# Own keys first at the end of a fused block's prelude, and two banks in turn for the rounded rows

## The chip, the cores and the metric

The kernel runs on one core of a Trainium2 chip. The metric is the device time of one execution in microseconds (us). The core's engines run programs of their own and meet only at semaphores: TensorE (PE in the profile, PEld for its weight loads), VectorE (DVE), ScalarE (ACT), GpSimd (POOL) and SyncE (SP, which issues most DMAs). A wait stops everything that stands behind it in the order of its engine.

## The reference

Four residual steps on x of 4 batches x 256 rows x 256 columns; every step reads the layer-normed x.

```python
x = x + tanh(g_xattn[0]) * L0_xattn(layernorm(x), ctx, mask)   # one head, keys and values are ctx
x = x + tanh(g_ffn[0])   * L0_ffn(layernorm(x), w1, w2, w3)    # rows rounded to 8 bit steps, weights to -1, 0, 1
x = x + tanh(g_xattn[1]) * L1_xattn(layernorm(x), ctx, ...)    # 16 query heads, 4 key heads, RMS norm, rotary
x = x + tanh(g_ffn[1])   * L1_ffn(layernorm(x), gate, ...)     # 32 experts, 6 of them for a row, and a shared one

def L0_ffn(x, w1, w2, w3):
    h = silu(bitlinear(x, w1)) * bitlinear(x, w3)              # 256 -> 704 columns
    return bitlinear(h, w2)                                    # 704 -> 256; bitlinear rounds rows and weights

def L1_xattn(x, ctx, ...):
    q, k, v = x @ wq, x @ wk, x @ wv                           # "own" keys and values
    k_ctx, v_ctx = ctx @ wk_ctx, ctx @ wv_ctx
    q, k, k_ctx = rms_norm of each; rotary on q and k
    out = softmax(q @ [k_ctx, k].T / sqrt(128) + causal) @ [v_ctx, v]
    return out @ wo
```

## The kernel before, in words

Rows are worked on in tiles of 128 (t = 0 to 7, two for a batch). The order of every engine is written out by hand, each wait by name. What comes before the loop over the batches is the prelude: the first attention and the whole first feed-forward for all tiles, and, for batch 0, the keys, values and the first queries of the second attention. Then `attention(b, range(8), True, True)` runs for three batches in a loop, each with 8 steps (one for a group of 4 query heads and a row tile) that also prepare the next batch; a last one without a next, and the experts.

Where the second attention and the experts need full precision, a float32 operand is split into a high part (ScalarE rounds it while copying) and a rest (VectorE subtracts, `rest`, L1545), and TensorE makes three products (`mm3`, L892 to L894).

Start of the feed-forward: VectorE rounds the rows (`whole_rows`, tensor xq), TensorE turns them for each batch into a PSUM bank (`turn_whole_rows`, L959; bank list XQ), ScalarE copies them to xqT (L668), and TensorE makes the up products of tile t (`up`, L971) into banks 0 to 2 or 3 to 5, in turn. The loop over tiles then has, for each: ScalarE's silu (`silu0`, L686), VectorE's product and scales (`hidden`, L1475), ScalarE's rounding (L695, L706), TensorE's turn of the hidden tile (`turn_hidden`, L983), ScalarE's copy (`move_hqT`, L678 and L679), TensorE's `down` (L992) and VectorE's sum into X (`add_ffn`, L1485). xq lies in the room that sil takes later. ScalarE also makes the high parts of wq, chunk by chunk (`high_chunk`, L637); it loads its silu table with a one-element activation behind the second copy (L671).

End of the prelude: rows 0 and 1 of the sum are normalised and turned (lnB). The own keys of batch 0, tiles 2 and 3, come from `first_key` (L907): product, raw copy on ScalarE (`key_raw`), squares (`key_square`), their sums on VectorE (`first_key_sum`, L1490), the rotary step (`first_turned`, L1519 to L1524); POOL makes the scales (`key_scales`, L500 to L504), VectorE multiplies (`norm_key`, L1684), TensorE turns the keys of a head (`turn_keys`, L1166), ScalarE and VectorE split them (KT). The own values are copied as high parts (`value_high`) and rests (`value_low`, L1456). `attention(-1, range(5, 8), False, True)` is the last part of the prelude: it makes the first queries (`query`, into bank 6), their raw copy (L802) and squares (L806), POOL's rotary products (L524 to L527), VectorE's sum (L1708), the turn (`turn_query`, L1188), the split (QT), the next query, and the scores; rows 2 to 7 are normalised and turned meanwhile (`norm_power(2, 8, 6)` on POOL, `normalise_rest`, `turn_rows`).

Before the change VectorE takes at the end, in this order:

```python
first_key_sum(2); first_turned(2); add_ffn(6); stats(5); value_low(2, 2)
first_key_sum(3); first_turned(3); value_low(3, 3); add_ffn(7)
stats(6); stats(7); variances(2, 8)
# attention(-1): step 5: square sum of the query, norm_key(2), norm_key(3)
#                step 6: sum of the query, rests of keys 0 and 1, rest of the query, normalise_rest, ...
```

TensorE takes: keys 2 and 3, down(6), turn of hidden tile 7, values 2 and 3, down(7), the first query (which waits for the third value rest), the turns of key heads 0 and 1, the turn of the query, the second query, the turns of key heads 2 and 3, rows 2 and 3, the scores.

Of the kernel before, what the change touches and what calls it, by code (L numbers as in the profile page):

```python
# [8 lines left out]
P = 128  # L9
B, L, D = 4, 256, 256  # L10
T = B * L // P
# [7 lines left out]
NH, NG, DH = 16, 4, 128  # L19
# [22 lines left out]
def build(nc, x, ctx_in, ctxT_in, mask, g_xattn, g_ffn, w1T, w3T, w2T, wq, wk, wv, wo, wkc, wvc,  # L42
          q_norm_w, k_norm_w, gateT, experts, cos, sin, out):
    with ExitStack() as es:
# [156 lines left out]
        xq = over("xq", [P, T, D], pa_at + 2 * 2816 + 3072 + 4096 + 2816 + 3072, BF16)  # L201
        hid = lay("hid", [P, 2, HID])
        wsum, wmean, wnorm, wscale = [lay(name, [P, 3]) for name in ("wsum", "wmean", "wnorm", "wscale")]
        tgw = lay("tgw", [P, 1])
# [144 lines left out]
        XQ = (7, 6, 5, 7)  # L349
# [93 lines left out]
        def _(pool):  # L443
# [73 lines left out]
            def attention(b, js, old, new):  # L517
                for j in js:
                    u = UB * b + j
                    if j + 2 < UB and old or j + 2 >= UB and new:  # L520

                        s2, t = (j + 2) % 4, j % 2
                        pool.wait_ge(q_moved, u + 3)
                        nc.gpsimd.tensor_tensor(heads(qf[:, :]), heads(qraw[:, :]), bc(CW[:, 0, t, :], REP), ALU.mult)  # L524
                        q, q2 = heads(qraw[:, :]), heads(qt2[:, :])
                        nc.gpsimd.tensor_tensor(q2[:, :, 0:h], q[:, :, h:DH], bc(SW[:, 0, t, 0:h], REP, h), ALU.mult)
                        nc.gpsimd.tensor_tensor(q2[:, :, h:DH], q[:, :, 0:h], bc(SW[:, 0, t, h:DH], REP, h), ALU.mult).then_inc(qt_done, 1)  # L527
                        if j == UB - 2 and not old:
                            norm_power(2, 8, 6)
# [20 lines left out]
                    if j + 2 < UB and old or j + 2 >= UB and new:  # L550
                        pool.wait_ge(qss_done, u + 3)
                        link(nc.gpsimd.tensor_tensor(qve[:, s2, :], qss[:, s2, :], numbers[:, 1:2].to_broadcast([P, REP]), ALU.add), qve_ready, u + 3)
                        nc.gpsimd.tensor_tensor(qsc[:, s2, :], qve[:, s2, :], minus_half[:, 0:REP], ALU.pow).then_inc(qsc_ready, 1)
                    if j == 2 and not new:
                        norm_power(0, 6, 7)
# [49 lines left out]
        def _(act):  # L605
# [60 lines left out]
            for b in range(B):  # L666
                act.wait_ge(xqT_done, b + 1)
                nc.scalar.activation(xqT[:, :, b * L:(b + 1) * L],  # L668
                                     ps[:, XQ[b], 0:L].bitcast(BF16).rearrange("p (k l) -> p k l", k=KD), ACT.Copy).then_inc(xqT_moved, 1)
                if b == 1:  # L670
                    nc.scalar.activation(magic[:, 1:2], magic[:, 0:1], ACT.Silu)  # L671
            high_chunk(3)
# [14 lines left out]

            act.wait_ge(dq_ready, 1)
            silu0(0)
            for t in range(T):  # L690
# [18 lines left out]
            move_hqT(T - 1)  # L709
# [3 lines left out]
            value_high(2, 2)  # L713
            key_square(3)
            value_high(3, 3)

            def attention(b, js, old, new):
# [26 lines left out]
                for j in js:  # L744
# [53 lines left out]
                    if s3:  # L798
                        act.wait_ge(q_done, u + 4)
                        if old or j > UB - 3:  # L800
                            act.wait_ge(qt_done, u + 3)
                        nc.scalar.activation(qraw[:, :], ps[:, 6, :], ACT.Copy).then_inc(q_moved, 1)  # L802
                        act.wait_ge(q_moved, u + 4)
                        if old or j > UB - 3:
                            act.wait_ge(qss_done, u + 3)
                        nc.scalar.activation(qsq[:, :], qraw[:, :], ACT.Square).then_inc(q_sq, 1)  # L806
                    if j == UB - 1 and not old:
                        move_lnT(B + 3, 2, 7)
# [78 lines left out]
        def _(pe):  # L887
# [61 lines left out]
            def turn_whole_rows(b):  # L949
                if b == 0:  # L950
                    pe.wait_ge(x1_done, T)
                if b == 3:
                    pe.wait_ge(xqT_moved, 1)
# [49 lines left out]
            pe.wait_ge(xqT_moved, B)  # L1003
            pe.wait_ge(v_lo, 2)
            up(1)
            for t in range(T + 1):
                if t + 2 < T:
                    up(t + 2)
                if t:
# [8 lines left out]
                    if t == 8:  # L1018
                        first_key(2, lnB, 2, 2)
                        pe.wait_ge(hid_done, 8)  # L1020
                        first_key(3, lnB, 2, 3)
                    down(t - 1)
# [107 lines left out]
            def attention(b, js, old, new):  # L1130
# [38 lines left out]
                def query(j):  # L1169
# [3 lines left out]
                    if j == (UB + 2 if old else UB) and new:  # L1173
                        pe.wait_ge(v_lo, 4 * bn + 3)
                    else:
                        pe.wait_ge(qT_lo, u)
# [66 lines left out]
                for j in js:  # L1243
# [38 lines left out]
                    if ending and j == 7:  # L1282
                        pe.wait_ge(w_split, 1)
                        up1(0, 0, 0, first=True)
                    if s3:
                        query(j + 3)
                    if j == UB - 2 and new:
                        turn_keys(2, NG)
# [35 lines left out]
        def _(v):  # L1324
# [207 lines left out]
            value_low(2, 2)  # L1532
            first_key_sum(3)
            first_turned(3)
            value_low(3, 3)
            add_ffn(T - 1)
            v.wait_ge(x2_done, T)
            stats(T - 2)
            chain(stats(T - 1))
            variances(2, 8)  # L1540

# [80 lines left out]
            def attention(b, js, old, new):  # L1622
# [119 lines left out]
                for j in js:  # L1742
# [60 lines left out]
                    if j == UB - 3 and not old:  # L1803
                        norm_key(2)
                        norm_key(3)
                    if j == UB - 2 and new:
                        keys_rest(2, NG)
# [116 lines left out]
```

## Time and profile before

| | us |
|---|---|
| median of 3 runs | 813.84 (813.52 to 814.15) |
| the profiled execution | 814.27 |
| its span | 812.5 |
| busy: TensorE | 738.4 (91%) |
| busy: VectorE | 573.1 (71%) |
| busy: ScalarE | 438.1 (54%) |
| busy: GpSimd | 311.0 (38%) |

The page cuts the span into 40 slices of 20.3 us and gives a digit for each, the busy share in tenths; PEclk is the clock that TensorE was granted, in tenths of full speed (2.4 GHz):

```profile
PE   3956758999899998999989999899999999999997
DVE  4979565679856788577896887776666666566665
ACT  2678444766657666566675665544434343333332
POOL 4135645459745687456874666300000000000000
PEclk9969868999999999999999999999999999999999
```

The prelude takes about the first seven slices, the second attention the slices to the middle, the experts the rest. A busy share is an average over different stages; what ends a stage is read from the chain of waits and the timeline.

### The profile page before, as it was taken

The page shows a single profiled execution, that of the slowest core. Times are in us where ns is not written, and L with a number is a line of the kernel's source. Part 1 is how long each engine was busy: PE and PEld are TensorE (multiplying, and loading weights), DVE is VectorE, ACT ScalarE, POOL GpSimd, SP SyncE. Part 2 cuts the span into 40 slices and gives each one's busy share as a digit, 9 for nine tenths or more (in the row PEclk, how much of TensorE's full clock was granted, in tenths as well). Part 3 has the DMA queues.
Part 4 walks back from the last instruction along what each step waited for, and adds up shares of the span by engine and source line. Part 5 has one row for each costly group of instructions (what it writes and reads, how often), then busy time and mean ns, then how long its engine had stood idle before and what let it go on. Part 6 is the DMA issues. An engine that isn't in the chain of part 4 may idle for free.

```text
span 812.5 us, 12057 instructions
## 1 busy us (share of the span) xinstructions
PE 738.4 (91%) x3764; PEld 581.2 (72%) x3764; DVE 573.1 (71%) x1111; ACT 438.1 (54%) x840; POOL 311.0 (38%) x368
## 2 busy tenths in 40 slices
PE   3956758999899998999989999899999999999997
PEld 3624347777667776678776777777888888888886
DVE  4979565679856788577896887776666666566665
ACT  2678444766657666566675665544434343333332
POOL 4135645459745687456874666300000000000000
PEclk9969868999999999999999999999999999999999
DMA  7800000000000000000001000125333333333321
GB/s 265 335 0 2 13 1 1 1 1 2 1 14 0 0 0 0 13 0 0 0 0 39 1 1 1 40 69 162 94 121 114 121 96 116 117 118 101 107 80 53
DMA packets 24942, 44.65 MB, mean 55 GB/s; under 512 B 2704, under 2 KB 9680, under 8 KB 24656
## 3 DMA queue, kind: packets, MB, share of 16 engines
q1 hardware_dynamic: 23376, 43.72, 16.6%
q10 hardware_dynamic: 1536, 0.56, 0.3%
q8 instruction: 15, 0.25, 0.1%
q14 instruction: 15, 0.12, 0.1%
HBM read 43.09 MB, written 1.18 MB: 54 GB/s over the span
## 4 chain that ended last, share of the span: by engine, by line
PE 66%; DVE 21%; ACT 5%; issue 5%; DMA 1%; DVEq 0%; SPq 0%; ACTq 0%
PE ps L892 14%; PE ps L894 13%; PE ps L893 13%; PE ps L1083 4%; PE ps L1085 4%; PE ps L1084 4%; DVE nmx L1629 3%; PE ps L1212 3%; PE ps L1142 3%; PE ps L1154 3%; DVE paT_lo L1545 3%; PE ps L1188 2%; DVE qf L1708 1%; DMA X<-in_x 1%; ACT pa L729 1%
## 5 line engine op out<-in xcount | busy, mean ns | idle before, releaser
L892 PE MATMUL ps<-lnT_hi,W_hi 128*128 128x512 f32 x272 | 106.0, 390 | 0.0
L562 POOL TENSOR_TENSOR pa<-pa,rin 128x384 f32<-128x384 f32 (+1 forms) x64 | 61.0, 953 | 117.6 <-DVE rin L1647 117.5
L893 PE MATMUL ps<-lnT_lo,W_hi 128*128 128x512 f32 x272 | 105.8, 389 | 0.0
L894 PE MATMUL ps<-lnT_hi,W_lo 128*128 128x512 f32 x272 | 105.8, 389 | 0.0
L836 ACT ACTIVATE aT_hi<-aT 128x512 fp32r<-128x512 f32 x68 | 43.0, 632 | 109.5 <-DVE aT L1572 109.4
L723 ACT ACTIVATE paT_hi<-ps 128x512 fp32r<-128x512 f32 x112 | 62.9, 597 | 67.6 <-PE ps L1212 67.4
L729 ACT ACTIVATE pa<-ps,nbq,qsc 128x384 f32<-128x384 f32 (+1 forms) x128 | 91.9, 730 | 5.7 <-DVE nbq L1636 5.7
L1545 DVE TENSOR_TENSOR paT_lo<-ps,paT_hi 128x512 fp32r<-128x512 f32 x112 | 73.3, 680 | 18.1 <-ACT paT_hi L723 18.1
L1545 DVE TENSOR_TENSOR aT_lo<-aT,aT_hi 128x512 fp32r<-128x512 f32 x68 | 47.1, 693 | 47.2 <-ACT aT_hi L836 47.2
L1831 DVE TENSOR_TENSOR hT<-hT,cb 128x512 f32<-128x512 f32 x64 | 44.3, 692 | 41.1 <-ACT hT L830 38.2
L1212 PE MATMUL ps<-identf,pa 128*128 128x128 f32 x448 | 62.8, 277 | 10.9 <-DVE paT_lo L1545 10.4
L830 ACT ACTIVATE hT<-ps 128x512 f32<-128x512 f32 x68 | 40.7, 598 | 57.1 <-PE ps L894 57.1
L1629 DVE TENSOR_REDUCE nmx<-ps 128x2 f32<-128x768 f32 (+1 forms) x64 | 69.2, 1081 | 2.0 <-PE ps L1203 1.6
L1212 PEld LDWEIGHTS ps<-identf,pa 128*128 128x128 f32 x448 | 48.7, 141 | 22.9 <-DVE paT_lo L1545 15.3
L894 PEld LDWEIGHTS ps<-lnT_hi,W_lo 128*128 128x128 f32 x272 | 51.1, 188 | 10.7
L893 PEld LDWEIGHTS ps<-lnT_lo,W_hi 128*128 128x128 f32 x272 | 51.1, 188 | 10.5
L892 PEld LDWEIGHTS ps<-lnT_hi,W_hi 128*128 128x128 f32 x272 | 51.0, 188 | 10.5
L1083 PE MATMUL ps<-aT_hi,W_hi 128*128 128x512 f32 x136 | 53.3, 392 | 1.1 <-DVE aT_lo L1545 1.1
L524 POOL TENSOR_TENSOR qf<-qraw,CW 128x512 f32<-128x512 f32 x32 | 41.3, 1289 | 30.8 <-ACT qraw L802 30.7
L1572 DVE TENSOR_TENSOR aT<-hT,ps 128x512 f32<-128x512 f32 x68 | 46.7, 687 | 8.8 <-PE ps L894 1.8
L1084 PE MATMUL ps<-aT_lo,W_hi 128*128 128x512 f32 x136 | 52.9, 389 | 0.0
L1085 PE MATMUL ps<-aT_hi,W_lo 128*128 128x512 f32 x136 | 52.9, 389 | 0.0
(259 smaller groups left out, 1853.6 us busy)
## 6 DMA issues: line engine op xcount, KB each, us to landing
cb<-c_rows SPq DMA_DIRECT2D x64, 256.0 KB, 3.5
kst<-in_experts SPq DMA_DIRECT2D x34, 384.0 KB, 3.0
wq_raw<-in_wq SPq DMA_DIRECT2D x1, 2048.0 KB, 13.0
wo_raw<-in_wo SPq DMA_DIRECT2D x1, 2048.0 KB, 19.4
X<-in_x SPq DMA_DIRECT2D x4, 256.0 KB, 4.7
ctxT<-in_ctxT_in SPq DMA_DIRECT2D x1, 1024.0 KB, 11.8
ctx_sb<-in_ctx_in SPq DMA_DIRECT2D x1, 1024.0 KB, 13.7
out_dram<-X SPq DMA_DIRECT2D x4, 256.0 KB, 2.5
```

Of the source, the lines that this page charges most:

```text
L562: nc.gpsimd.tensor_tensor(pa[:, s, i, 0:n], pa[:, s, i, 0:n], rin[:, s, i:i + 1].to_broadcast([P, n]), ALU.mult).then_inc(pn_done, 1)
L723: nc.scalar.activation(paT[0][:, k, :], ps[:, 4 + tp_index(0, j, k, new) % 2, :], ACT.Copy).then_inc(tp_hi, 1)
L729: nc.scalar.activation(pa[:, s, i, 0:n], ps[:, i, 0:n], ACT.Exp, bias=nbq[:, s, i:i + 1], scale=qsc[:, j % 4, i:i + 1], accum_out=esum[:, ...
L892: mm(out, lhs[0], rhs[0], start=start, stop=False)
L893: mm(out, lhs[0], rhs[1], start=False, stop=False)
L894: return mm(out, lhs[1], rhs[0], start=False, stop=stop)
L1083: mm(o, hi, x_hi, start=start, stop=False, skip_group_check=True)
L1084: mm(o, hi, x_lo, start=False, stop=False, skip_group_check=True)
L1085: last = mm(o, lo, x_hi, start=False, stop=stop, skip_group_check=True)
L1212: last = tr(ps[:, 4 + tp_index(0, j, k, new) % 2, i * P:(i + 1) * P], pa[:, j % 2, i, k * P:(k + 1) * P], identf[:, :])
L1545: return nc.vector.tensor_tensor(parts[1], src, parts[0].bitcast(F32), ALU.subtract)
L1629: nc.vector.tensor_reduce(nmx[:, s, at], ps[:, at, 0:n], AX.X, ALU.max, negate=True).then_inc(nmx_done, 1)
```

## The change

The banks of the turned rows become (7, 6, 7, 6), each waiting for the copy two before; xq gets its own room; ScalarE takes the third and fourth copy behind the first silu and the fourth high part of wq ahead of it; up(1) no longer waits for all copies, up(2) does. At the end of the prelude every engine's order is changed: ScalarE copies key 3 ahead of the last hidden tile and both value high parts behind the first query's square; TensorE makes the first query behind the turn of hidden tile 7, then values 2 and 3 and down(7), and turns key heads 2 and 3 ahead of the second query; VectorE takes both value rests, the sum of tile 7, the statistics and variances behind the query's square sum, around the two key scalings; POOL's power of the variances goes behind the query's scale. The first query no longer waits for a value rest. The number of operations stays the same.

```diff
@@ -198,9 +198,9 @@
         hq = lay("hq", [P, 2, HID], BF16, 2)
         hqT = lay("hqT", [P, 2, HC, P], BF16, 2)
         sil = lay("sil", [P, 2, HID])
-        xq = over("xq", [P, T, D], pa_at + 2 * 2816 + 3072 + 4096 + 2816 + 3072, BF16)
         hid = lay("hid", [P, 2, HID])
         wsum, wmean, wnorm, wscale = [lay(name, [P, 3]) for name in ("wsum", "wmean", "wnorm", "wscale")]
+        xq = lay("xq", [P, T, D], BF16, 2)
         tgw = lay("tgw", [P, 1])
         magic = lay("magic", [P, 3])
         valid = lay("valid", [P, B])
@@ -346,7 +346,7 @@
                 return [w[:, :, c * 512:(c + 1) * 512] for w in parts[0]]
             return [w[:, 4 * (c - 4):4 * (c - 3), :] for w in parts[1]]
 
-        XQ = (7, 6, 5, 7)
+        XQ = (7, 6, 7, 6)
         SIDES = (((0, 512, 0), (512, HID, 512)), ((0, 320, 704), (320, HID, 1024)))
         UB = 2 * NG
         N = (E + NSH) // 2
@@ -525,8 +525,6 @@
                         q, q2 = heads(qraw[:, :]), heads(qt2[:, :])
                         nc.gpsimd.tensor_tensor(q2[:, :, 0:h], q[:, :, h:DH], bc(SW[:, 0, t, 0:h], REP, h), ALU.mult)
                         nc.gpsimd.tensor_tensor(q2[:, :, h:DH], q[:, :, 0:h], bc(SW[:, 0, t, h:DH], REP, h), ALU.mult).then_inc(qt_done, 1)
-                        if j == UB - 2 and not old:
-                            norm_power(2, 8, 6)
 
                     if j == UB - 3 and not old:
                         pool.wait_ge(k_ssq, 4)
@@ -551,6 +549,8 @@
                         pool.wait_ge(qss_done, u + 3)
                         link(nc.gpsimd.tensor_tensor(qve[:, s2, :], qss[:, s2, :], numbers[:, 1:2].to_broadcast([P, REP]), ALU.add), qve_ready, u + 3)
                         nc.gpsimd.tensor_tensor(qsc[:, s2, :], qve[:, s2, :], minus_half[:, 0:REP], ALU.pow).then_inc(qsc_ready, 1)
+                        if j == UB - 2 and not old:
+                            norm_power(2, 8, 6)
                     if j == 2 and not new:
                         norm_power(0, 6, 7)
                     if j + 1 < UB and old or j + 1 >= UB and new:
@@ -663,13 +663,10 @@
                     nc.scalar.activation(XN[:, t, :], XN[:, t, :], ACT.Identity, bias=magic[:, 0:1], scale=qs[:, t:t + 1]).then_inc(x_round, 1)
                 value_high(half, 3 + half)
             high_chunk(2)
-            for b in range(B):
+            def move_xqT(b):
                 act.wait_ge(xqT_done, b + 1)
                 nc.scalar.activation(xqT[:, :, b * L:(b + 1) * L],
                                      ps[:, XQ[b], 0:L].bitcast(BF16).rearrange("p (k l) -> p k l", k=KD), ACT.Copy).then_inc(xqT_moved, 1)
-                if b == 1:
-                    nc.scalar.activation(magic[:, 1:2], magic[:, 0:1], ACT.Silu)
-            high_chunk(3)
 
             def move_hqT(t):
                 s = t % 2
@@ -685,8 +682,14 @@
                     act.wait_ge(hid_done, t - 1)
                 nc.scalar.activation(sil[:, t % 2, :], psf[:, at:at + HID], ACT.Silu, scale=dq1[:, t:t + 1]).then_inc(sil_done, 1)
 
+            move_xqT(0)
+            move_xqT(1)
+            nc.scalar.activation(magic[:, 1:2], magic[:, 0:1], ACT.Silu)
+            high_chunk(3)
             act.wait_ge(dq_ready, 1)
             silu0(0)
+            move_xqT(2)
+            move_xqT(3)
             for t in range(T):
                 s = t % 2
                 if t + 1 < T:
@@ -706,13 +709,11 @@
                 nc.scalar.activation(hq[:, s, :], hid[:, s, :], ACT.Identity, bias=magic[:, 2:3]).then_inc(hq_done, 1)
                 if t in (1, 2):
                     key_square(t - 1)
-            move_hqT(T - 1)
             key_raw(2, 0)
             key_square(2)
             key_raw(3, 1)
-            value_high(2, 2)
+            move_hqT(T - 1)
             key_square(3)
-            value_high(3, 3)
 
             def attention(b, js, old, new):
                 bn = b + 1
@@ -804,6 +805,9 @@
                         if old or j > UB - 3:
                             act.wait_ge(qss_done, u + 3)
                         nc.scalar.activation(qsq[:, :], qraw[:, :], ACT.Square).then_inc(q_sq, 1)
+                    if j == UB - 3 and not old:
+                        value_high(2, 2)
+                        value_high(3, 3)
                     if j == UB - 1 and not old:
                         move_lnT(B + 3, 2, 7)
                     if j == 1 and old and new:
@@ -949,8 +953,8 @@
             def turn_whole_rows(b):
                 if b == 0:
                     pe.wait_ge(x1_done, T)
-                if b == 3:
-                    pe.wait_ge(xqT_moved, 1)
+                if b >= 2:
+                    pe.wait_ge(xqT_moved, b - 1)
                 for i in range(2):
                     t = 2 * b + i
                     pe.wait_ge(xq_done, t + 1)
@@ -1000,9 +1004,9 @@
             up(0)
             turn_whole_rows(2)
             turn_whole_rows(3)
-            pe.wait_ge(xqT_moved, B)
             pe.wait_ge(v_lo, 2)
             up(1)
+            pe.wait_ge(xqT_moved, B)
             for t in range(T + 1):
                 if t + 2 < T:
                     up(t + 2)
@@ -1015,11 +1019,8 @@
                         pe.wait_ge(hid_done, 7)
                         first_key(2, lnB, 0, 0)
                         first_key(3, lnB, 0, 1)
-                    if t == 8:
-                        first_key(2, lnB, 2, 2)
-                        pe.wait_ge(hid_done, 8)
-                        first_key(3, lnB, 2, 3)
-                    down(t - 1)
+                    if t < T:
+                        down(t - 1)
 
             pe.wait_ge(wqo_split, 4)
             pe.wait_ge(gate_split, 1)
@@ -1170,8 +1171,10 @@
                     u, t, g = UB * b + j, j % 2, j % UB // 2
                     if j == UB:
                         pe.wait_ge(lnB_done, bn + 1)
-                    if j == (UB + 2 if old else UB) and new:
+                    if j == UB + 2 and old and new:
                         pe.wait_ge(v_lo, 4 * bn + 3)
+                    elif j == UB and not old:
+                        pass
                     else:
                         pe.wait_ge(qT_lo, u)
                     for k in range(KD):
@@ -1282,9 +1285,19 @@
                     if ending and j == 7:
                         pe.wait_ge(w_split, 1)
                         up1(0, 0, 0, first=True)
+                    if j == UB - 2 and not old:
+                        turn_keys(2, NG)
+                    if j == UB - 3 and not old:
+                        pe.wait_ge(hqT_moved, T)
+                        pe.wait_ge(lnB_done, 1)
                     if s3:
                         query(j + 3)
-                    if j == UB - 2 and new:
+                    if j == UB - 3 and not old:
+                        first_key(2, lnB, 2, 2)
+                        pe.wait_ge(hid_done, 8)
+                        first_key(3, lnB, 2, 3)
+                        down(T - 1)
+                    if j == UB - 2 and old and new:
                         turn_keys(2, NG)
                     if j >= UB - 2 and not old:
                         if j == UB - 2:
@@ -1529,16 +1542,8 @@
             first_turned(2)
             add_ffn(T - 2)
             stats(T - 3)
-            value_low(2, 2)
             first_key_sum(3)
             first_turned(3)
-            value_low(3, 3)
-            add_ffn(T - 1)
-            v.wait_ge(x2_done, T)
-            stats(T - 2)
-            chain(stats(T - 1))
-            variances(2, 8)
-
             nc.vector.memset(csum[:, :], 0.0).then_inc(x3_done, 1)
             def rest(parts, src):
 
@@ -1801,8 +1806,15 @@
                         v.wait_ge(q_sq, u + 4)
                         nc.vector.tensor_reduce(qss[:, (j + 3) % 4, :], heads(qsq[:, :]), AX.X, ALU.add).then_inc(qss_done, 1)
                     if j == UB - 3 and not old:
+                        value_low(2, 2)
                         norm_key(2)
                         norm_key(3)
+                        value_low(3, 3)
+                        add_ffn(T - 1)
+                        stats(T - 2)
+                        v.wait_ge(x2_done, T)
+                        chain(stats(T - 1))
+                        variances(2, 8)
                     if j == UB - 2 and new:
                         keys_rest(2, NG)
                     if j >= UB - 2 and not old:
```

## Rows read from the trace of the kernel before

**Rows 1.** Stretches: length, busy us of PE, PEld, DVE, ACT, POOL; clock, DMA

```profile
44.00:57.60 13.60, 8.51 (x38) 4.64 (x39) 9.56 (x26) 9.70 (x16) 7.56 (x3) 0.50 0.00 1
...
97.59:99.24 1.65, 1.61 (x6) 1.02 (x6) 1.61 (x4) 0.00 (x1) 0.97 (x3) 1.00 0.00 0
...
102.00:112.20 10.20, 6.04 (x21) 4.96 (x22) 5.97 (x17) 2.05 (x4) 4.45 (x6) 0.50 0.01 2
112.20:119.10 6.90, 4.31 (x31) 3.58 (x29) 5.10 (x10) 5.13 (x10) 3.94 (x5) 0.99 0.00 0
...
125.90:132.70 6.80, 4.22 (x29) 3.02 (x27) 5.30 (x8) 3.00 (x7) 2.19 (x4) 1.00 0.00 0
```

**Rows 2.** Timeline, feed-forward start: start, us, engine, line, operation, tiles, [idle]

```profile
50.40 0.20 ACT L671 ACTIVATE magic<-magic 128x1 f32<-128x1 f32 x1
50.40 1.38 PE L971 MATMUL ps<-w3q,xqT 128*128 128x320 bf16 x4
...
51.58 1.06 PE L959 MATMUL ps<-identb,xq 128*128 128x128 bf16 x8
...
52.24 1.08 ACT L668 ACTIVATE xqT<-ps 128x512 bf16<-128x512 bf16 x2 [1.65 <-PE ps L959]
53.22 1.06 ACT L637 ACTIVATE wq_hi<-wq_raw 128x1024 fp32r<-128x1024 f32 x1
...
53.38 1.36 PE L971 MATMUL ps<-w1q,xqT 128*128 128x512 bf16 x4 [0.75 <-ACT xqT L668]
...
54.16 0.85 ACT L686 ACTIVATE sil<-ps,dq 128x704 f32<-128x704 f32 x1
...
54.53 1.38 PE L971 MATMUL ps<-w3q,xqT 128*128 128x320 bf16 x4
55.05 0.89 DVE L1475 TENSOR_TENSOR hid<-ps,sil 128x704 f32<-128x704 f32 x1 [3.87 <-ACT sil L686]
...
57.71 0.89 DVE L1475 TENSOR_TENSOR hid<-ps,sil 128x704 f32<-128x704 f32 x1
```

**Rows 3.** Chain of waits, prelude end: start, us, engine, tile, line

```profile
84.07 5.75 PE ps L907 x8
...
93.32 0.69 DVE kss L1490
...
97.44 0.59 DVE kss L1490
...
103.40 1.30 DVE kst L1684 x2
104.75 1.97 PE ps L1166 x8
...
108.23 0.70 DVE QT_lo L1545
108.98 0.80 PE ps L892
...
111.48 0.44 PE ps L894
```

**Rows 4.** Timeline at the prelude's end, single durations

```profile
91.08 3.70 PE L907 MATMUL ps<-kvw,lnB 128*128 128x512 f32 x8
...
91.78 0.26 ACT L679 ACTIVATE hqT<-ps 64x128 bf16<-64x128 bf16 x1
...
98.85 2.09 POOL L504 TENSOR_TENSOR krs<-kve,minus_half 128x8 f32<-128x8 f32 x1
...
102.52 0.36 DVE L1348 TENSOR_SCALAR ve<-mv 128x6 f32<-128x6 f32 x1
...
102.82 0.72 POOL L527 TENSOR_TENSOR qt<-qraw,SW 128x256 f32<-128x256 f32 x1
...
107.38 0.69 DVE L1545 TENSOR_TENSOR KT_lo<-ps,KT_hi 128x512 fp32r<-128x512 f32 x1 [0.16 <-ACT KT_hi L762]
```

**Rows 5.** Line of the key scalings: ns min, median, max; first, last start

```profile
L1684 DVE TENSOR_TENSOR kst<-kst,krs x4: 680/686/1195, 103.4 to 208.1; 128x512 f32<-128x512 f32 x4
```

## The prediction

> **What bounds the kernel now.** I read the page first: its slices show the granted clock of TensorE below full speed only between the third and the seventh slice, which is the time between the first attention's end and the loop over the batches. There no engine is full, so the question is which wait ends last. The chain of waits over that stretch answers it, and the timeline gives the durations; the stretches cut at the clock's changes say what TensorE ran at.
>
> Two places stand out. At the start of the feed-forward the two last copies of turned rows (L668) and the fourth high part of wq (L637) stand on ScalarE between the first up product, which ends at 51.78, and its silu at 54.16 [rows 2]. The silu has its inputs 2.4 us before it starts, because ScalarE works in program order.
>
> At the end of the prelude the chain goes from the two own key products (end 89.82) over ScalarE to the sum of key tile 2 at 93.32, then stays on VectorE up to the scaled keys of 103.40, and only then reaches the key turns at 104.75, the split query at 108.23 and the second query at 108.98 [rows 3]. TensorE's keys were done 14 us before their turning. In between VectorE works off, in order, both key tiles, both value rests, the last two feed-forward sums, statistics and variances. While it does, TensorE runs dry and its clock falls to the low level (0.50, 1.2 GHz) for 102.0 to 112.2 [rows 1]. Whatever reaches the second query earlier moves all that follows, since from there a loop runs whose steps wait only for each other.
>
> **The start of the feed-forward.** The bank list (7, 6, 7, 6) frees bank 5, into which up(1) writes, so up(1) no longer waits for all four copies; and xq gets room of its own instead of that of sil, so silu0(0) may run before the rows 4 to 7 are turned. New order on ScalarE: copies 0 and 1, the small silu, high part 3, silu0(0), copies 2 and 3.
>
> The high part takes 1.06 and can start at 50.40 + 0.20 = 50.60, when the small silu ends [rows 2]. So it ends at 51.7, under up(0), which ends at 50.40 + 1.38 = 51.78. silu0(0) then runs 51.82 to 52.67 (0.85) and hid(0) starts at 52.7 instead of 55.05: 2.3 us. This isn't all kept. TensorE turns rows until 51.58 + 1.06 = 52.64, and up(1) takes 53.38 to 54.53 + 1.38 = 55.91, that is 2.53, at the low clock [rows 1, 2]. Started at 52.64 instead of 53.38 it ends at 55.17; silu0(1) (0.85) ends at 56.05, hid(1) starts at 56.1 instead of 57.71: 1.6 us. VectorE's chain of hid(0) (55.05 to 57.71, 2.66) would be through at 55.4 and is not what is late. The two copies (1.08) lie at 52.7 to 53.8, while ScalarE waits for up(1) anyway; up(2), which now waits for them, starts after up(1) at 55.17. From hid(1) on the eight tiles are paced by ScalarE and VectorE themselves, so the shift stays. I take 1.6; the bounds are 1.0 (a later tile held by something that didn't move) and 2.3 (TensorE back at the high clock within up(1), so that hid(0)'s 2.3 count).
>
> **The end of the prelude**, in the times of before; the 1.6 comes off afterwards. ScalarE now takes key tile 3 raw before it moves the last turned hidden tile. The products are at 89.82, the move ends as before at 91.78 + 0.26 = 92.04, the square, about half of the 1.28 that raw copy and square take between 92.04 and 93.32, at 92.7 [rows 3, 4]. So the sum of key 3 starts at 92.75 instead of 97.44, if VectorE is free: key 2 gets its raw copy and square at its own product's end, half way through the 5.75, so by 88.3; summing and turning it is under 3 us by what key 3 takes inside 97.44 to 102.88, and the add of tile 6 ends by about 92.5.
>
> From there VectorE's order sets the pace. What stood in 97.44 to 102.52 + 0.36 = 102.88 (sum and turning of key 3, a value rest, the last sum, statistics, variances) is 5.44 and all of it still stands ahead of the query's add. Added ahead of it: the other value rest 0.69, the query's square sum 0.69, both key scalings 1.30; then the add 0.69, two key rests 1.38, the query's rest 0.70 (one rest is 0.69, and the sum of 0.69 at 93.32 and the add are of the same size) [rows 3, 4]. Together 5.44 + 0.69 + 0.69 + 1.30 + 0.69 + 1.38 + 0.70 = 10.9, and 0.3 for hand-offs: the query's rest ends at 92.75 + 11.2 = 103.95 instead of 108.23 + 0.70 = 108.93. That is 5.0 us.
>
> What must be there in time for that sum:
> - POOL's key scales. Before, they ended 98.85 + 2.09 = 100.94, that is 2.9 after the key sum's end; now 93.4 + 2.9 = 96.3, and VectorE asks at about 97.0. POOL's wo split ends before both. Then POOL turns the query, as before 102.82 + 0.72 - 100.94 = 2.6: ready 98.9, asked for at 101.2. The variance power now stands behind the query's scale on POOL; it comes some 1 us before VectorE's rows 2 and 3 want it, and those stand behind the query's rest, off this path.
> - TensorE's first query, free of the value wait, starts at 92.1 when the hidden tile is moved; then the value products (3.70), then down(7). The query ran at the high clock, with TensorE busy 1.61 of 1.65 [rows 1]. That is 92.1 + 1.6 + 3.7 = 97.4 for the second value tile, and VectorE takes its rest at 98.3, after ScalarE's 0.6. This cover is the thinnest, 0.3 us, and holds only at the high clock.
> - The turns of keys 2 and 3, moved ahead of the second query, fit between the first query's turn and its rest; they cost TensorE 1.3 to 2.0 that it idles now. Behind the second query the chain is ScalarE's and VectorE's as before, so I give their removal from there nothing.
> - SP's load of batch 1's context waits for the value products, 2.6 us later than before; it is used in the loop's second step.
>
> The second query ran at the low clock, 108.98 to 111.48 + 0.44, 2.94 [rows 3]; at the high one it would be 2.94 - 1.61 = 1.3 less. With a long gap and only turns ahead of it I leave it low and add nothing.
>
> **A shared port.** Key scaling reads two SBUF tensors and now lies beside POOL's query work. Four such scalings took 680 to 1195 ns, median 686 [rows 5], so a beside-POOL one may cost 0.51 more; two of them 1.0.
> The Trainium skill (SBUF — State Buffer, "Who interferes with whom") says that a VectorE instruction with two SBUF inputs contends with a GpSimd instruction that reads SBUF, and the one issued second waits the other out. By that rule both scalings would wait and the gain would be 1.0 less; the one long scaling of four agrees with it, three do not show it. It is a rival below.
>
> **The sum.** 1.6 + 5.0 = 6.6. The profiled execution took 814.27 with a span of 812.5; 1.77 lie around the span and stay. 814.27 - 6.6 = 807.7; that execution is 0.43 above the median of the runs shown (813.84), so against that median 807.2.
>
> **The rivals.**
> - *Scalings beside POOL.* As above: gain 5.6, time 808.2. For: one row of four. Against: 0.65 us of slack on POOL's side.
> - *The feed-forward's start is hidden.* A later tile is held by ScalarE and gives back the 1.6: 808.8. For: ScalarE and VectorE are nearly full there. Against: nothing in these tiles comes from outside.
> - *Keys at the high clock.* The own keys' eight passes took 5.75 [rows 3], the same eight passes on the values 3.70 [rows 4]. If earlier work keeps the clock up for the keys too, 2.05 more come off: 805.2. For: those passes start 1.6 earlier behind the same work. Against: nothing in the change fills TensorE ahead of them.
> - *Values late.* If first query and values run at the low clock, they take up to 1.3 + 3.7 longer (the second query's difference, and twice 3.70), of which 0.3 are covered; the gain drops by 4.7 at most, and a part of it would lie beside VectorE's other work: I put it at 811. For: the values now stand behind one more thing. Against: TensorE is at work without a gap of 1 us from 84 on.
> - *Slower: the clock falls in the attention's first tiles.* The stretches 112.2 to 119.1 and 125.9 to 132.7 run at the high level with TensorE busy 4.31 and 4.22 [rows 1]. Between the last down product and the second query TensorE now does only turns. If that leaves the low level in force through both stretches, their 8.5 us take twice as long: 814.27 - 0.43 - 6.6 + 8.5 = 815.7. It decides from 6.6 of the 8.5 on the path. Against: the clock rose within the second query's length here (112.2), and that query comes earlier.
> - *It does nothing*: something outside holds the loop's start: 813.8. Against: neither a DMA nor SP is in the chain after 82.
>
> **The numbers.** Forecast 807.2: 0.62, by itself 805.8 to 808.9 (the feed-forward's bounds, and 0.8 either way for where the clock changes). Scalings 0.10, hidden start 0.08, keys high 0.09, values late 0.05, slower 0.04, nothing 0.02. The range 804.5 to 810.8 leaves out the last two, part of the values' case, and the tails. A measurement of this kernel tells about 0.2%, 1.6 us, from no change. Faster by more than that: 0.94, same 0.02, slower 0.04.
>
> **What would show it.** hid(1) about 1.6 earlier, with ScalarE's silu0(0) right behind up(0); key 3's sum within 1 us of key 2's work on VectorE; VectorE without a gap from there to the query's rest; key turns some 8 us earlier; the second query 6.6 earlier, and the same shift at the loop's first step. A gap on VectorE ahead of the scalings (krs) or the second value rest would prove the cover wrong; a shift at the second query that is gone at 140 would mean the clock or the loop gave it back.

## The result and the profile after

The changed kernel takes 809.88 us (median of 5 runs, 809.37 to 810.61) against 813.97 before: 0.9947 of it, 95% interval 0.9933 to 0.9962, or 4.1 us less. The forecast was 6.6 less. 809.88 lies in the range 804.5 to 810.8, but not in the forecast's own 805.8 to 808.9: the direction and the places were right, both terms of the sum were too large.

Here is the chain of waits of the changed kernel at the prelude's end (start, us, engine, tile, line):

```profile
83.55 3.73 PE ps L911 x4
...
88.69 0.69 DVE kss L1503
89.37 2.45 DVE kt L1532
...
94.34 0.58 DVE kss L1503
...
98.17 2.57 DVE kst L1689 x2
...
103.79 1.12 PE ps L1191 x4
104.90 1.71 PE ps L1167 x8
106.61 0.50 PE ps L896
```

The order is the one forecast: the sum of key 3 and the scalings stand where they should, and the turns of keys 2 and 3 are ahead of the second query. But the sum of key 3 starts at 94.34 (97.44 in [rows 3]), not at 91.2, and two VectorE steps are far longer than before: the first rotary product (L1532) and the two scalings (L1689; 1.30 in [rows 3]). The timeline shows what lies beside them (start, us, engine, line, operation, tiles):

```profile
88.69 0.69 DVE L1503 TENSOR_REDUCE kss<-kt 128x4 f32<-128x512 f32 x1 [3.58 <-ACT kt L647]
89.19 2.34 POOL L497 TENSOR_TENSOR wo_lo<-wo_raw,wo_hi 128x1024 fp32r<-128x1024 f32 x1
89.29 2.53 DVE L1532 TENSOR_TENSOR kt<-kst,SW 128x256 f32<-128x256 f32 x1
...
91.74 0.41 DVE L1533 TENSOR_TENSOR kt<-kst,SW 128x256 f32<-128x256 f32 x1
...
97.80 1.26 POOL L524 TENSOR_TENSOR qf<-qraw,CW 128x512 f32<-128x512 f32 x1
98.17 2.57 DVE L1689 TENSOR_TENSOR kst<-kst,krs 128x512 f32<-128x512 f32 x2
99.02 1.17 POOL L526 TENSOR_TENSOR qt<-qraw,SW 128x256 f32<-128x256 f32 x1
```

GpSimd's subtraction for the wo split runs from 89.19 to 91.53. The product issued 0.1 after it ends at 91.82, 0.29 after the subtraction; the product right behind, of the same size, takes 0.41. Before, VectorE worked on the keys only when that split was over, so the trace of before shows no such case.

At the feed-forward's start ScalarE's silu runs at 51.49, right behind up(0), and the first hidden product at 52.37. Most of what was won there was given back on the way. The rows below are, for the kernel before and then for the changed one, the first copy of turned rows and the hidden product of tile 7, for the changed one the own keys as well (the hidden product at 55.36 is that of tile 1):

```profile
48.00 1.08 ACT L668 ACTIVATE xqT<-ps 128x512 bf16<-128x512 bf16 x2 [0.16 <-PE ps L959]
79.59 0.88 DVE L1475 TENSOR_TENSOR hid<-ps,sil 128x704 f32<-128x704 f32 x1
```

```profile
47.61 1.08 ACT L668 ACTIVATE xqT<-ps 128x512 bf16<-128x512 bf16 x2 [0.16 <-PE ps L963]
55.36 0.89 DVE L1488 TENSOR_TENSOR hid<-ps,sil 128x704 f32<-128x704 f32 x1 [0.36 <-ACT sil L683]
78.65 0.87 DVE L1488 TENSOR_TENSOR hid<-ps,sil 128x704 f32<-128x704 f32 x1
83.47 6.01 PE L911 MATMUL ps<-kvw,lnB 128*128 128x512 f32 x8
```

The stretches of the changed kernel (length, busy us of PE, PEld, DVE, ACT, POOL; clock, DMA):

```profile
54.00:60.90 6.90, 4.61 (x32) 2.60 (x31) 6.05 (x18) 6.32 (x10) 2.43 (x2) 0.99 0.00 0
60.90:67.60 6.70, 5.75 (x26) 3.04 (x24) 4.99 (x15) 5.37 (x9) 0.00 (x0) 0.50 0.00 0
67.60:81.30 13.70, 9.22 (x72) 5.72 (x70) 12.98 (x33) 11.05 (x19) 13.17 (x10) 1.00 0.01 2
```

The clock rises earlier, at 54, and falls again at 60.9, when TensorE had for 3 us only a turned hidden tile and a down product to do. For 6.7 us it runs at the low level (1.2 GHz), and VectorE is less busy than in the stretches around. Before, the clock was at the high level there:

```profile
57.60:81.50 23.90, 15.55 (x119) 9.55 (x116) 22.58 (x56) 21.56 (x34) 12.42 (x9) 1.00 0.01 1
```

Executions differ by 3.2 us in when the feed-forward begins (45.94 to 49.12 in the profiles). So I compare profiles counted from the first copy of turned rows (48.00 before, 47.61 after); each number is a start or end in the timeline less that one. "Keys to rest" goes from the start of the own keys' products to the end of the first query's rest.

| kernel | tile 2's hidden product | tile 7's | keys' start | keys to rest | scores read | median us |
|---|---|---|---|---|---|---|
| before | 12.38 | 31.59 | 36.00 | 24.92 | 67.69 | 813.97 |
| changed | 10.41 | 31.04 | 35.86 | 22.79 | 65.21 | 809.88 |

Of the 3.7 us between the two spans 0.39 is that start, 0.14 was won up to the keys, 2.13 from there to the query's rest, 0.21 up to the first scores' maxima (the second query's last pass took 0.41 instead of 0.63, at the high clock), and 0.8 further on (half of it by the maxima at 140.42 of before).

### The profile page after: what moved, and what is told of

Same layout as the page of the kernel before. It is cut to its first block, busy times and chain, and to the rows that moved or that the text cites. A ratio compares the mean times of both kernels' runs of the same rounds, so it can differ in the third digit from the quotient of the medians.

```text
span 808.8 us, 12058 instructions
## 1 busy us (share of the span) xinstructions
PE 738.5 (91%) x3764; PEld 582.0 (72%) x3764; DVE 577.8 (71%) x1111; ACT 438.1 (54%) x840; POOL 311.5 (39%) x368
## 4 chain that ended last, share of the span: by engine, by line
PE 68%; DVE 19%; issue 6%; ACT 5%; DMA 1%; DVEq 0%; SPq 0%; ACTq 0%
PE ps L896 14%; PE ps L898 13%; PE ps L897 13%; PE ps L1084 4%; PE ps L1086 4%; PE ps L1085 4%; DVE nmx L1634 3%; PE ps L1215 3%; PE ps L1143 3%; PE ps L1155 3%; DVE paT_lo L1550 3%; PE ps L1191 2%; PE ps L975 1%; DVE qf L1713 1%; DMA X<-in_x 1%
## 5 line engine op out<-in xcount | busy, mean ns | idle before, releaser
L562 POOL TENSOR_TENSOR pa<-pa,rin 128x384 f32<-128x384 f32 (+1 forms) x64 | 60.9, 951 | 117.4 <-DVE rin L1652 117.3
L1215 PE MATMUL ps<-identf,pa 128*128 128x128 f32 x448 | 62.9, 277 | 10.8 <-DVE paT_lo L1550 10.3
```

The source lines that it names most:

```text
L562: nc.gpsimd.tensor_tensor(pa[:, s, i, 0:n], pa[:, s, i, 0:n], rin[:, s, i:i + 1].to_broadcast([P, n]), ALU.mult).then_inc(pn_done, 1)
L1215: last = tr(ps[:, 4 + tp_index(0, j, k, new) % 2, i * P:(i + 1) * P], pa[:, j % 2, i, k * P:(k + 1) * P], identf[:, :])
```

## The experiments

Theory *port*: VectorE's steps with two SBUF operands wait out the GpSimd operation that is under way, and that took nearly 3 of the 5.0 us. Theory *clock*: the start's gain was lost to the clock's fall at 61. Rivals: VectorE's order is simply longer than summed, and ScalarE and VectorE pace the tiles so that the start is given back in any case.

**The two halves alone.**

```diff
  # e1_ffn_start: before, with
- XQ = (7, 6, 5, 7)
+ XQ = (7, 6, 7, 6)          # and xq's own room, ScalarE's order, up(1) ahead of the wait for all copies
  # e2_keys_first: the changed kernel, with those four undone
```

> Only the feed-forward's start is changed (banks, xq's room, ScalarE's order); the end of the prelude is that of before. Theory clock: tile 2's hidden product is 2.0 to 2.4 us earlier, and what arrives at tile 7 depends on the granted clock behind it: 1.9 or more where TensorE stays at the high level through the tiles, about 0.5 where it falls for one stretch as in the changed kernel. Time 812.0 to 813.5 with before at 814. Rival: the tiles are paced by ScalarE and VectorE in such a way that the start is given back whatever the clock does; then tile 7 is within 0.6 of before with the clock high all the way.

> Only the end of the prelude is changed; the feed-forward's start is that of before. Theory port: the first rotary product of key 2 on VectorE lands at another point of GpSimd's wo split, so it is not stretched by 2.1 us as in the changed kernel but by under 1; the query's rest ends 3 to 4.5 us earlier than before, time 810 to 811. Rival schedule: VectorE's queue is simply longer than I summed and the long product is a wait for an input; then the product takes 2.5 again, the query's rest ends 2.1 earlier, time 811.5 to 812.

e1: 813.79 against 814.49 on the same chip, ratio 0.9989 (0.9968 to 1.0009), no difference that can be told, and above the 813.5 expected at most. Its profile has the clock high from 51.6 to 75.5; tile 7 is at 29.30, the full 2.29 ahead of before. So the tiles don't give it back by themselves. Then the own keys took 6.38, all but the end at the low clock (75.5 to 85.7), and 1.28 arrived at the query's rest.

e2: 810.11, 0.9944 (0.9923 to 0.9965): the end of the prelude alone brings what the whole change brings. My expectation for the first product held (0.60), but it just passed the wait to the second:

```profile
87.75 0.60 DVE L1529 TENSOR_TENSOR kt<-kst,SW 128x256 f32<-128x256 f32 x1
88.16 2.40 POOL L497 TENSOR_TENSOR wo_lo<-wo_raw,wo_hi 128x1024 fp32r<-128x1024 f32 x1
88.27 2.57 DVE L1530 TENSOR_TENSOR kt<-kst,SW 128x256 f32<-128x256 f32 x1
```

The query's rest came 1.9 earlier, not 3 to 4.5. That is the rival's number, while the time is the port theory's; the next runs tell them apart.

**Operand from PSUM; scalings first.**

```diff
  # e3_turn_from_psum: both rotary products of the own keys
- nc.vector.tensor_tensor(k2[:, :, 0:h], k[:, :, h:DH], ...)
+ nc.vector.tensor_tensor(k2[:, :, 0:h], heads(ps[:, i - 2, :])[:, :, h:DH], ...)
  # e4_scale_first: GpSimd, ahead of the first query's products
+ pool.wait_ge(kf_own, 2)
```

> The changed kernel; the two rotary products of the own keys read the raw key from its PSUM bank instead of its SBUF copy, so they have one SBUF input. Theory port: the first product of key 2 takes 0.4 to 0.6 us instead of 2.53 beside the same GpSimd subtraction, the query's rest ends about 2 us earlier, time 807.5 to 808.5 with the changed kernel at 809.9. Rival schedule (it waits for an input): still over 2 us, time unchanged.

> The changed kernel; GpSimd waits for both key scalings before it starts the first query's rotary products. Theory port: the two scalings take 1.3 us together instead of 2.57, GpSimd's two small products 0.72 each instead of 1.17; GpSimd ends its query work at about the same time, the query's rest is 0.5 to 1.2 earlier, time 808.8 to 809.5. Rival schedule: the scalings stay long and GpSimd's later start costs 0.5 to 1.3: 810.3 to 811.

The timeline of e3:

```profile
88.04 2.35 POOL L497 TENSOR_TENSOR wo_lo<-wo_raw,wo_hi 128x1024 fp32r<-128x1024 f32 x1
88.14 0.41 DVE L1533 TENSOR_TENSOR kt<-ps,SW 128x256 f32<-128x256 f32 x1
...
88.47 0.41 DVE L1534 TENSOR_TENSOR kt<-ps,SW 128x256 f32<-128x256 f32 x1
88.91 2.02 DVE L1536 TENSOR_TENSOR kst<-kst,CW 128x512 f32<-128x512 f32 x1
```

With one SBUF operand both products take 0.41 beside the same subtraction. The next step, the product with the cosine, reads two SBUF tensors and waits: it ends at 90.93, 0.54 after GpSimd's 90.39. It is the pair of operands that waits, not an input that comes late. Keys to rest 21.38, 1.41 less than in the changed kernel; 808.03, 0.9919 (0.9899 to 0.9940).

e4's scalings take 1.28 together, 1.29 less than in the changed kernel, but only 0.4 of that is left at the rest: from the start of key 3's sum to the rest's end, by the timeline, 11.58 against 12.01, keys to rest 22.38. Its 809.20 (0.9923, 0.9896 to 0.9951; executions from 806.3 to 812.05) can't be told from the changed kernel's. VectorE now waits for GpSimd's later query products:

```profile
102.65 0.69 DVE L1715 TENSOR_TENSOR qf<-qf,qt 128x512 f32<-128x512 f32 x1 [0.69 <-POOL qt L529]
```

So the long scalings are real, but most of one side's wait is only exchanged for the other's.

**GpSimd's split out of the way.**

```diff
  # e5_split_later: chunks 6 and 7 of the split behind norm_power(2, 8, 6); e6_port_free: the wait of e4 too
- for c in range(4, 8): split_chunk(c)
+ for c in range(4, 6): split_chunk(c)
  # e9_split_early: chunks 4 to 6 ahead of norm_power(0, 2, 5), only chunk 7 left in that loop's place, and TensorE's
  #   wait for the split counts 7 chunks instead of 4; e10_early_and_scale: the wait of e4 too
+ for early in (4, 5, 6): split_chunk(early)
```

> The changed kernel with the last two chunks of GpSimd's wo split moved behind its power of the variances, so that GpSimd is idle while VectorE turns the own keys. Theory port: both rotary products of key 2 take 0.42, the product with the cosine 0.69 (the turn from PSUM only handed the wait on to that one, 2.02); from the keys' start to the query's rest 20.2 to 21 us instead of 22.8, so about 2 us off: 807.5 to 808.5 with the changed kernel near 810. Rival schedule: GpSimd's load there does not matter, VectorE still needs over 2 us for one of these steps: no change; or the chunks delay the second query's work on GpSimd by 2: up to 811.

> As the kernel with the later split, and GpSimd also waits for both key scalings before the first query's products. Theory port: both collisions are gone, keys' start to the query's rest 19.5 to 20.3 us, 2.5 to 3.3 less than the changed kernel; 806.7 to 807.7. This is the size of the sum for the prelude's end that I gave (5.0 before 24.9). Rival schedule: at most one of the two counts, 808 to 809.5.

> The changed kernel with three chunks of GpSimd's wo split moved into the 11 us in which it waits for the first variances, beside VectorE work with at most one SBUF operand; only one chunk is left behind the context keys. Theory port: no rotary step and not the split of lnB is stretched by GpSimd, rows 2 to 7 are normalised at 0.73 a pair (3.58 and 2.68 with the later split), only the two scalings stay near 2.2 together; from the keys' start to the query's rest 20.3 to 21.3 us, and the shift is kept to the scores: 806.5 to 808. Rival: the chunks stretch VectorE's work in the tiles or delay the variance power, tile 7 is later: 809 to 811.

> As the early split, and GpSimd waits for both scalings before the first query's products. Theory port: keys' start to the query's rest 19.5 to 20.3, scalings 1.28, another 0.5 to 1 off: 806 to 807.5. Rival: GpSimd's later start is now the last to arrive: no gain over the early split.

e5 and e6 bring the rest to where the theory puts it: every rotary step at 0.41 to 0.69, keys to rest 20.84 and 20.10. That is 4.8 less than before in e6, close to the 5.0 of the sum. The times don't follow and lie above both expected ranges (809.75, 0.9923, 0.9903 to 0.9943; 809.78, 0.9933, 0.9914 to 0.9952): the moved chunks now run into the normalising of rows 2 to 7. In e6:

```profile
103.17 3.58 DVE L1374 TENSOR_SCALAR XN<-X,mv,rstd 128x256 f32<-128x256 f32 x2
...
104.24 2.36 POOL L497 TENSOR_TENSOR wo_lo<-wo_raw,wo_hi 128x1024 fp32r<-128x1024 f32 x1
...
107.74 2.39 POOL L497 TENSOR_TENSOR wo_lo<-wo_raw,wo_hi 128x1024 fp32r<-128x1024 f32 x1
...
108.86 2.68 DVE L1374 TENSOR_SCALAR XN<-X,mv,rstd 128x256 f32<-128x256 f32 x2
...
110.09 1.31 POOL L526 TENSOR_TENSOR qf<-qraw,CW 128x512 f32<-128x512 f32 x1
```

A pair of these takes 0.73 in the changed kernel. From the rest to the first maxima e6 needs 8.42, the changed kernel 6.56; the second query's products on GpSimd are also late. e9 does the chunks during the tiles, where VectorE has steps with at most one SBUF operand, and the pair is at its usual time (third row):

```profile
96.40 2.58 DVE L1690 TENSOR_TENSOR kst<-kst,krs 128x512 f32<-128x512 f32 x2
103.82 0.69 DVE L1551 TENSOR_TENSOR QT_lo<-ps,QT_hi 128x512 fp32r<-128x512 f32 x1 [0.64 <-ACT QT_hi L784]
104.42 0.73 DVE L1371 TENSOR_SCALAR XN<-X,mv,rstd 128x256 f32<-128x256 f32 x2
```

Keys to rest 20.31, 807.12, 0.9915 (0.9900 to 0.9930), below the changed kernel's 0.9933 to 0.9962. Of the 3.1 us that its scores are read ahead of the changed kernel's 0.8 were there at the keys already, as the clock did not fall in its tiles. e10 (808.33, 0.9927, 0.9913 to 0.9941) shows no gain over it in time; from key 3's sum to the rest it needs 11.68 against 12.02, and as in e4 VectorE waits 0.69 for GpSimd, which was the rival's case.

**The clock.**

```diff
  # e7_clock_ffn: per tile 0 to 4, ahead of down's wait for the copied hidden tile
+ for _ in range(8): mm(ps[:, 7, D:512], xqT[:, 0, 0:P], w1q[:, 0, 0:256], start=True, stop=True)
  # e8_port_and_clock: e6, e7, and such products of 512 columns (nobody reads them):
  #   6 ahead of the wait for the copy of turned hidden tile 5, 4 ahead of the turn of hidden tile 6,
  #   6 before and 6 behind the turns of key heads 0 and 1
  # e11_early_and_clock: the same on e10; e12_changed_again: the changed kernel
```

> The changed kernel plus eight products of 256 columns per tile 0 to 4 on TensorE, into unused columns of bank 7 that nobody reads, where TensorE waits for the copy of the turned hidden tile. Theory clock: the granted clock stays at the high level from the first rise to tile 6, tile 7's hidden product is 1.7 to 2.3 us earlier than before, counted from the first copy of turned rows, instead of 0.55; time 0.5 to 1.5 below the changed kernel. Rival pacing: ScalarE and VectorE take the start back with the clock high too: tile 7 at most 0.8 earlier, time unchanged or up to 1 slower by the added products.

> The later split, the scalings ahead of GpSimd's query work, and unread products on TensorE in the tiles, ahead of the own keys, and around the first turns of keys. If both theories hold: the own keys' eight passes near 3.7 instead of 6.0, the second query near 1.7 instead of 2.5 to 2.9, time 803 to 806. If the added products stand in TensorE's way: no better than the port-free kernel, 807 to 809.

> Early split, scalings first, and the unread products on TensorE. If port and clock costs add up: keys at 3.7, nothing of VectorE stretched, the scores about 10 us earlier than before: 802 to 804.5. If the port's part is already hidden once TensorE is fast: as the run with the later split, 805 to 806.

> The changed kernel as it stands, on this chip, for comparison with its variants: 809 to 811. Theory clock: its profile may or may not show the fall of the clock at 61; with the fall tile 7 is 0.5 to 1.2 earlier than before counted from the first copy of turned rows, without it 1.7 to 2.3.

e7's stretch that answers to the one at the low clock above:

```profile
60.90:67.60 6.70, 6.54 (x53) 4.44 (x54) 6.33 (x17) 6.70 (x12) 0.92 (x2) 1.00 0.01 2
```

The clock is high from 54.5 to 78.4 and tile 7 comes at 29.72, 1.87 ahead of before; 808.06, 0.9916 (0.9904 to 0.9929). e12, the changed kernel again, has the fall (61.6 to 68.4), tile 7 at 31.15, and the first product at 2.43; 810.34, 0.9948 (0.9933 to 0.9962). The fall isn't in every profile: e4 and e9, where TensorE takes the tiles in the same order, did without, with tile 7 at 29.84 and 30.21. In e3 and e6 the low stretch was half as long (59.9 to 63.3 and 60.8 to 64.2), and tile 7 lies between, at 30.39 and 30.40. So it is the clock that takes the start back, and it differs from execution to execution. The mean clock of whole executions points the same way: the changed kernel took 809.88 to 810.61 where it was 0.974 and 809.37 and 809.54 where it was 0.98; in e12 810.26 to 811.96 at 0.974, 808.59 and 809.27 at 0.978.

e8 and e11 take both costs away, and keep the clock up for the own keys and the second query too, which ran at the low level for the most part before and after the change: 805.43 (0.9883, 0.9868 to 0.9898) and 803.11 (0.9874, 0.9854 to 0.9894). So they show more than the two terms lost. In e11 the clock stays up until the second query is long done:

```profile
81.39 3.70 PE L914 MATMUL ps<-kvw,lnB 128*128 128x512 f32 x8
...
92.17 1.28 DVE L1705 TENSOR_TENSOR kst<-kst,krs 128x512 f32<-128x512 f32 x2
```

```profile
53.80:108.50 54.70, 45.45 (x279) 27.82 (x281) 45.00 (x109) 39.10 (x65) 36.95 (x30) 1.00 0.02 6
```

The own keys take 3.70 instead of 6.01, and the first maxima come at 57.78, 9.9 us ahead of before. e11 beats both kernels: 0.9874 of before is 10.3 us off, against 4.1.

| kernel | tile 2's hidden product | tile 7's | keys' start | keys to rest | scores read | median us |
|---|---|---|---|---|---|---|
| e1 | 10.09 | 29.30 | 34.17 | 25.47 | 66.40 | 813.79 |
| e2 | 12.37 | 31.59 | 36.00 | 23.00 | 65.21 | 810.11 |
| e3 | 10.20 | 30.39 | 35.26 | 21.38 | 62.34 | 808.03 |
| e6 | 10.32 | 30.40 | 35.27 | 20.10 | 63.79 | 809.78 |
| e7 | 10.50 | 29.72 | 34.59 | 22.51 | 62.86 | 808.06 |
| e9 | 10.63 | 30.21 | 35.08 | 20.31 | 62.15 | 807.12 |
| e11 | 10.52 | 30.21 | 34.29 | 18.00 | 57.78 | 803.11 |

## Why the prediction was right and where it was wrong

- *The two places* were the right ones. Both orders did what the text says: silu0(0) right behind up(0), key 3's sum and the scalings earlier, the second query 2.7 earlier.
- *The start of the feed-forward, 1.6.* hid(1) came 1.96 ahead (55.36, counted from the first copy). The failed step is "so the shift stays": 0.55 was left at tile 7 and 0.14 at the keys. The bound I gave from below, 1.0, rested on the tiles being paced by ScalarE and VectorE alone; where the clock fell TensorE paced them. e7 gives the size without the fall, 1.87.
- *The end of the prelude, 5.0.* It measured 2.13. The failed step is the start of the chain, where the text has "summing and turning it is under 3 us" for key 2 and tile 6 added "by about 92.5": the turning was priced from a stretch in which GpSimd was idle or on small operations, and now it lay beside the wo split, of which I only said that it ends in time. One step took 2.53 for 0.42, and summing and turning key 2 took 4.92 (88.69 to 93.61). Key 3's sum started 10.78 after the keys' start (94.25 in the timeline, less 83.47); the prediction had 8.75 (92.75 - 84.00), and e6, without the split there, has 8.97. Some 2.0 of the 2.9 us that are missing lie there, the rest behind it. Without the split and with the scalings ahead of GpSimd's query, e6 has 4.82 in all.
- *The port as a rival* was weighed at the scalings, at 1.0, and came out there at 1.28 (2.57 for 1.29). By e4 and e10 only 0.3 to 0.4 of this reaches the query's rest, since GpSimd then ends its work on the query later. The rule was right at the scalings too, but the place where it cost most, the rotary step of key 2, was not looked at. The Trainium skill (SBUF — State Buffer, "Who interferes with whom") says that a VectorE instruction with two SBUF inputs contends with a GpSimd instruction that reads SBUF, and that the later one is held up until the earlier is through. The trace agrees: 0.29 and 0.54 after GpSimd's end in the changed kernel and e3, and no wait with one operand in PSUM.
- *Values in time, variance power in time*: these covers held; there is no gap on VectorE ahead of the scalings or the second value rest. *VectorE without a gap to the query's rest* did not hold: the rest waited for ScalarE's copy of the turned query, 0.64 against 0.16 before, and the sum has no term for it:

```profile
108.23 0.69 DVE L1545 TENSOR_TENSOR QT_lo<-ps,QT_hi 128x512 fp32r<-128x512 f32 x1 [0.16 <-ACT QT_hi L782]
```

```profile
105.57 0.69 DVE L1550 TENSOR_TENSOR QT_lo<-ps,QT_hi 128x512 fp32r<-128x512 f32 x1 [0.64 <-ACT QT_hi L783]
```

TensorE's turn of the query took 1.12 there, at the low clock; in e6 it took 0.66, at the high one, and the wait was 0.18.

- *Keys at the high clock* did not come by itself (6.01); e11 has the 3.70 that this rival priced. *Slower by the clock*: the low level was not in force through both later stretches.
- *The range* was met in part by luck. At the query's rest 2.3 us were won (0.14 and 2.13); 813.97 less these is 811.7, above the range's 810.8. Of the 3.7 us between the two profiles the other 1.4 are the earlier start of the feed-forward in that execution (0.39) and what came behind the rest (0.21 and 0.8); the prediction gave nothing to either.

Why the clock falls in some executions and not in others of the same order is left open, as is what brought the last 0.8 us behind the first scores.

## What to carry to other kernels

Moving work earlier moves it beside other work: for each step, look what GpSimd does in the new place, and whether both read SBUF. A VectorE step with two SBUF operands can take GpSimd's whole remaining time; an operand from PSUM (e3) frees it, and so does GpSimd's long work in another place (e9), if nothing there waits for it in its turn, as the normalising did in e6. Where TensorE waits in short gaps, price what is won at both clock levels; a few unread products in the gaps can be worth more than the order: 5.2 us from e10 to e11, against 4.1 for the change.

## What the hardware showed

Two tensor_scalar steps, each with one SBUF tensor and two scalars per row, took 3.58 instead of 0.73 beside GpSimd's wo split (e6), so not only steps with two SBUF tensors wait. The same split of the normalised rows took 0.68 in the trace of before and 2.86 after, by which of the two engines was first. Before, GpSimd came second and took 2.69 instead of 2.35:

```profile
82.64 0.68 DVE L1511 TENSOR_TENSOR lnB_lo<-lnB,lnB_hi 128x512 fp32r<-128x512 f32 x1
82.85 2.69 POOL L497 TENSOR_TENSOR wo_lo<-wo_raw,wo_hi 128x1024 fp32r<-128x1024 f32 x1
```

After, VectorE came 0.05 later than GpSimd:

```profile
81.86 2.35 POOL L497 TENSOR_TENSOR wo_lo<-wo_raw,wo_hi 128x1024 fp32r<-128x1024 f32 x1
81.91 2.86 DVE L1524 TENSOR_TENSOR lnB_lo<-lnB,lnB_hi 128x512 fp32r<-128x512 f32 x1
```
